# Cross-attention and quantised FFN: scores issued by two groups at a time, a deeper pipeline, and one bank for the values' product

## The edit

TensorE's step is split into two halves of two groups: the bias matmuls of both column groups come first, then the row and column scores of one group and of the other. The column scores are those of the batch before (row group g runs beside column group g + 1 or g - 1), and have four banks instead of three. o has one bank, in whose other half it is turned; the product with the values follows two steps behind the row scores instead of one, turning and division three steps behind, y six, and its maximum eight. VectorE divides between the first and the second row maximum of a step, and normalises q and takes the first layernorm's statistics at its end, a step earlier than they were. GpSimd pads the values a step later, keeps two sets of the second layernorm's scale and shift, and no longer clears the 32 unused partitions of h's last chunk; instead the quantised weights' padding is cleared once, and the gate and up matmuls and what reads them run on all 128 partitions.

```diff
--- before.py
+++ after.py
...
-        o_ps = [psum[:, 6 + n, 0:2 * S] for n in range(2)]
+        col_scores = [psum[:, n, :] for n in (1, 4, 5, 6)]
+        o_ps = psum[:, 7, 0:2 * S]
+        turned_ps = psum[:, 7, 2 * S:4 * S]
         w_turn = psum[:, 0, :].bitcast(BF16)[:, 0:2 * NCH * P].rearrange("p (u c i) -> p u c i", u=2, c=NCH)
...
+        def exchanged(n):
+            return n + 1 - 2 * (n % 2)
...
-        LEAD, LAG = 3, 4
-        FILL = 8
+        LEAD, LAG = 3, 8
         WEIGHTS = 12
...
-        WARM = {-2: (8, 0, 0, 0), -1: (12, 0, 0, 0), 0: (0, 2, 2, 3), 1: (2, 2, 1, 1)}
+        WARM = {-2: (8, 0), -1: (12, 0), 0: (2, 5), 1: (4, 2)}
...
+                    wait_load(pool, ctx_here, jv)
+                    wait(pool, pv_done, v - 1)
+                    vp = v_pad[:, pv].rearrange("k (u s) w -> k u s w", s=2)
+                    for s in range(2):
+                        pool.tensor_tensor(
+                            vp[:, :, s, s * DK:(s + 1) * DK],
+                            ctx_sb[:, v, :].rearrange("k (u s d) -> k u s d", s=2, d=DK)[:, :, s, :],
+                            ones_tile[:, 0:D // 2].rearrange("k (u d) -> k u d", d=DK), ALU.mult).then_inc(v_padded, 1)
+                if exists(ja, pa, NB):
                     pool.wait_ge(q_hi, a + 1)
...
-                if FILL <= b < FILL + NBLK:
-                    pool.wait_ge(q_lo, min(a + 1, NB))
-                    pool.memset(h[CH[-1]:P, b - FILL, NCH - 1, :], 0.0).then_inc(h_filled, 1)
-                    pool.wait_ge(h_filled, b - FILL + 1)
...
-                if pa == 0:
-                    rstd_of(ja + 1)
+                if b == WEIGHTS + 10:
+                    pool.wait_ge(gu_prep, 5)
+                    pool.wait_ge(q_lo, a + 1)
+                    pool.wait_ge(x1_done, r + 1)
+                    pool.memset(gu_q[CH[-1]:P, :, NCH - 1, :], 0.0).then_inc(pad_cleared, 1)
+                    pool.wait_ge(pad_cleared, 1)
+                m = (b - 5) // 2
...
+                if b % 2 == 1 and 0 <= m < NB // 2:
+                    pool.wait_ge(stats2, m + 1)
+                    pool.tensor_scalar(ve2[:, :], bn2[:, m % 2, 2:6:3], 1.0 / D, EPS, ALU.mult,
+                                       ALU.add).then_inc(var2, 1)
+                    wait(pool, rstd2_done, 2 * m)
+                    pool.tensor_scalar(neg_mean2[:, :], bn2[:, m % 2, 1:5:3], -1.0, 0.0, ALU.mult,
+                                       ALU.add).then_inc(var2, 1)
+                    pool.wait_ge(var2, 2 * m + 2)
+                    wait(pool, y_done, 2 * (m - 1))
+                    pool.tensor_tensor(rstd2[:, m % 2, :], ve2[:, :], minus_half[:, :], ALU.pow).then_inc(rstd2_done, 1)
+                    pool.wait_ge(rstd2_done, 2 * m + 1)
+                    pool.tensor_tensor(shift2[:, m % 2, :], neg_mean2[:, :], rstd2[:, m % 2, :], ALU.mult).then_inc(rstd2_done, 1)
+                if norm_pair(b) is not None:
+                    rstd_of(norm_pair(b))
             rstd_of(0)
             for_batches(pool, step)
...
-                        act.wait_ge(col_scored, cb + 1)
-                        wait(act, pv_done, number(jb, pb) - 1)
-                        act.activation(probs[:, pb, (g + 1) % NG, :], col_scores[cb % 3], ACT.Exp,
+                o = b - 3
+                e = b - 6
+                def exponential(n):
+                    s = NG * (b - 1) + n
+                    c = exchanged(s)
+                    if 1 <= b <= NB:
+                        act.wait_ge(col_scored, s + 1)
+                        wait(act, pv_done, b - 2)
+                        act.activation(probs[:, (b - 1) % 2, c % NG, :], col_scores[s % 4], ACT.Exp,
                                        scale=SCALE).then_inc(exped, 1)
-                jo, po = later(j, p, -2)
-                o = number(jo, po)
-                if exists(jo, po, NB):
+                if 0 <= o < NB:
                     act.wait_ge(pv_done, o + 1)
                     wait(act, r_turned, o)
...
-                exponential(0)
                 if exists(ja, pa, NB):
                     wait_load(act, ctx_here, ja)
                     wait_stack(act, k_stacked, a - PBUF)
...
                 if exists(ja, pa, NB):
                     act.wait_ge(q_normed, a + 1)
@@ -519,14 +531,12 @@
                         ACT.Copy).then_inc(q_hi, 1)
                 exponential(2)
...
-                    act.activation(y[:, e, :], x1[:, e, :], ACT.Identity, scale=rstd2[:, pe_:pe_ + 1],
-                                   bias=shift2[:, pe_:pe_ + 1]).then_inc(y_done, 1)
-                if is_batch(j, p, WEIGHTS + 2):
+                if 0 <= e < NB:
+                    m = e // 2
+                    act.wait_ge(rstd2_done, 2 * m + 2)
+                    act.activation(y[:, e, :], x1[:, e, :], ACT.Identity, scale=rstd2[:, m % 2, e % 2:e % 2 + 1],
+                                   bias=shift2[:, m % 2, e % 2:e % 2 + 1]).then_inc(y_done, 1)
+                if b == WEIGHTS + 2:
...
             def step(j, p):
                 b = number(j, p)
-                j1, p1 = later(j, p, 1)
-                jm, pm = later(j, p, -1)
-                m = number(jm, pm)
-                jo, po = later(j, p, -2)
-                o = number(jo, po)
-                for g in range(NG):
-                    group = slice(ROWS * g, ROWS * (g + 1))
-                    if isinstance(j, int) and b in WARM:
-                        warm(WARM[b][g], psum[:, 7, :])
-                    js, ps = later(j, p, 0 if g >= 3 else -1)
-                    gs = (g + 1) % NG
-                    cs = NG * number(js, ps) + gs
-                    rows_now = exists(j, p, NB)
-                    cols_now = exists(js, ps, NB)
-                    bank = col_scores[cs % 3]
-                    if cols_now:
-                        pe.wait_ge(maxed, cs + 1)
-                        wait(pe, exped, cs - 2)
+                for half in range(2):
+                    if b in WARM:
+                        warm(WARM[b][half], psum[:, 7, :])
+                    rows = [NG * b + 2 * half + n for n in range(2)] if 0 <= b < NB else []
+                    place = NG * (b - 1) + 2 * half
+                    places = [place, place + 1] if 1 <= b <= NB else []
+                    for s in places:
+                        c = exchanged(s)
+                        pe.wait_ge(maxed, c + 1)
+                        wait(pe, exped, s - 3)
                         for t in range(NT):
-                            pe.matmul(bank[:, t * S:(t + 1) * S], neg_max[:, gs, t:t + 1].to_broadcast([P, P]),
+                            pe.matmul(col_scores[s % 4][:, t * S:(t + 1) * S],
+                                      neg_max[:, c % NG, t:t + 1].to_broadcast([P, P]),
                                       ident_b[:, :], start=(t == 0), stop=False, skip_group_check=True)
-                    if rows_now:
-                        if g == 0:
-                            wait_stack(pe, k_stacked, b)
-                            wait_stack(pe, q_stacked, b)
-                        wait(pe, maxed, NG * b + g - 2)
-                    def row(t):
-                        return pe.matmul(row_scores[(NG * b + g) % 3][:, t * S:(t + 1) * S], q_stack[group, b % STACKS, t, :],
-                                         k_stack[group, b % STACKS, t, :], start=True, stop=True)
-                    def col(t):
-                        rows_of = slice(ROWS * gs, ROWS * (gs + 1))
-                        return pe.matmul(bank[:, t * S:(t + 1) * S], k_stack[rows_of, number(js, ps) % STACKS, t, :],
-                                         q_stack[rows_of, number(js, ps) % STACKS, t, :], start=False, stop=(t == NT - 1),
-                                         skip_group_check=True)
-                    for t in range(NT):
-                        if rows_now:
-                            scored = row(t)
-                            if t == NT - 1:
-                                scored.then_inc(row_scored, 1)
-                        if cols_now:
-                            turned = col(t)
-                            if t == NT - 1:
-                                turned.then_inc(col_scored, 1)
-                    if g == 3 and exists(jm, pm, NB):
+                    if rows and half == 0:
+                        wait_stack(pe, k_stacked, b)
+                        wait_stack(pe, q_stacked, b)
+                    for n in range(2):
+                        if rows:
+                            wait(pe, maxed, rows[n] - 2)
+                        for t in range(NT):
+                            if rows:
+                                r = rows[n]
+                                group = slice(ROWS * (r % NG), ROWS * (r % NG + 1))
+                                scored = pe.matmul(row_scores[r % 3][:, t * S:(t + 1) * S],
+                                                   q_stack[group, b % STACKS, t, :],
```

(181 more changed lines are left out.)

10 lines of the change are left out of this document (1 added, 9 removed).

## The program it belongs to

```
x, ctx: (32, 128, 128) f32;  16 heads of 8;  I = 352
x = x + attention(layernorm(x), k=ctx, v=ctx)        # softmax(q k^T / sqrt(8)) v
x = x + ffn(layernorm(x))
ffn(x): xq   = fake_quant(x,  sigmoid(clip_x) * max|x| / 127)       # max over the whole tensor
        h    = silu(xq Wg^T) * (xq Wu^T)                            # Wg, Wu, Wd fake-quantised by row
        out  = fake_quant(h, sigmoid(clip_down) * max|h| / 127) Wd^T
```

## The kernel as it stood

| | before |
|---|---|
| runs | 207.92, 208.68, 208.82 us; median 208.68 us |
| profiled execution | 207.71 us, span 205.9 us |
| busy | PE 174.3, VectorE (DVE) 168.8, ScalarE (ACT) 149.6, GpSimd (POOL) 138.2 us |
| row maxima, line 832 | 128 of 685 ns; 15.5 us of idle VectorE ahead of them |
| exponentials, line 486 | 128 of 596 ns |
| copy of o, line 494 | 32, median 383 ns, the first at 18.1 us and the last at 148.7 us |
| matmuls that turn o, line 668 | 64 of 300 ns; 7.8 us of idle ahead, waiting for the copy |
| reciprocal and division, lines 864 and 869 | 249 and 292 ns (mean between 40 and 120 us) |
| clearing h, line 403 | 8 of 519 ns on GpSimd |

### Profiler output for the unedited kernel

The page is one execution under the profiler, slowest core; times in us unless marked ns, Lnnn a source line. Parts: engine busy times, 40 slices in busy tenths (PEclk is TensorE's granted clock), DMA queues, the critical chain, the costliest instruction groups (busy, mean ns, idle before and its releaser), DMA issues.

```text
span 205.9 us, 7539 instructions
## 1 busy us (share of the span) xinstructions
PE 174.3 (85%) x2886; PEld 117.0 (57%) x2886; DVE 168.8 (82%) x348; ACT 149.6 (73%) x311; POOL 138.2 (67%) x300
## 2 busy tenths in 40 slices
PE   4999999998979879899999999999978767485750
PEld 1357776675657647676676677767744232134640
DVE  3388898988958997999999999879442999996893
ACT  3338779787575959688797797787867999817930
POOL 7856598787877797797897877645421676501782
PEclk9999999999979999999999999999999999998596
DMA  4455576495853445344754434410000000000355
GB/s 140 89 127 118 117 115 121 83 131 90 120 130 66 92 81 104 89 94 109 80 107 102 88 71 56 79 31 2 3 0 0 3 0 0 0 0 3 97 159 153
DMA packets 48979, 15.71 MB, mean 76 GB/s; under 512 B 35824, under 2 KB 48944, under 8 KB 48944
## 3 DMA queue, kind: packets, MB, share of 16 engines
q1 hardware_dynamic: 48944, 15.23, 37.5%
HBM read 4.74 MB, written 2.10 MB: 33 GB/s over the span
## 4 chain that ended last, share of the span: by engine, by line
PE 38%; issue 17%; ACT 17%; POOL 16%; DVE 7%; SPq 2%; DMA 1%; ACTq 0%; POOLq 0%; DVEq 0%
PE psum L632 8%; PE psum L660 8%; PE psum L623 8%; PE psum L679 7%; ACT ctx_sb L554 4%; POOL rstd L415 4%; PE psum L668 3%; POOL q_parts L396 3%; ACT q_parts L516 2%; DVE hq L942 2%; ACT o_sb L494 2%; ACT probs L486 2%; ACT hi L577 2%; POOL h L403 1%; DVE h L918 1%
## 5 line engine op out<-in xcount | busy, mean ns | idle before, releaser
L832 DVE TENSOR_REDUCE neg_max<-psum 128x4 bf16<-128x512 f32 x128 | 87.0, 685 | 15.5 <-PE psum L632 15.1
L486 ACT ACTIVATE probs<-psum 128x512 f32<-128x512 f32 x128 | 74.6, 596 | 8.8 <-PE psum L637 7.5
L623 PE MATMUL psum<-ident_b,neg_max 128*128 128x128 bf16 x512 | 50.8, 222 | 0.0
L637 PE MATMUL psum<-q_stack,k_stack 32*128 32x128 f16 x512 | 50.4, 217 | 0.0
L632 PE MATMUL psum<-k_stack,q_stack 32*128 32x128 f16 x512 | 50.4, 217 | 0.0
L623 PEld LDWEIGHTS psum<-ident_b,neg_max 128*128 128x128 bf16 x512 | 32.1, 98 | 14.1 <-issue 6.1
L632 PEld LDWEIGHTS psum<-k_stack,q_stack 32*128 32x128 f16 x512 | 28.4, 93 | 14.4 <-issue 1.5
L660 PE MATMUL psum<-probs,v_pad 128*32 128x128 f32 x1024 | 35.5, 280 | 0.0
L390 POOL TENSOR_TENSOR k_parts<-ctx_sb,k_parts 128x256 f16<-128x256 f32 x32 | 21.4, 668 | 14.7 <-ACT k_parts L508 14.6
L527 ACT ACTIVATE y<-x,shift,rstd 128x128 f32<-128x128 f32 x32 | 15.9, 500 | 21.0 <-POOL shift L417 21.0
L637 PEld LDWEIGHTS psum<-q_stack,k_stack 32*128 32x128 f16 x512 | 28.4, 93 | 0.3
(11 more groups left out here) (85 smaller groups left out, 255.0 us busy)
## 6 DMA issues: line engine op xcount, KB each, us to landing
x_sb<-in_x_dram SPq DMA_DIRECT2D x16, 128.0 KB, 2.4
ctx_sb<-in_ctx_dram SPq DMA_DIRECT2D x16, 128.0 KB, 2.5
out_dram<-x SPq DMA_DIRECT2D x8, 256.0 KB, 2.3
k_stack<-k_parts SPq DMA_TRANSPOSE x32, 2.6
q_stack<-q_parts SPq DMA_TRANSPOSE x32, 2.7
w_dn<-in_L_ffn_w_down_dram SPq DMA_DIRECT2D x1, 176.0 KB, 4.4
w_gu<-in_L_ffn_w_gate_dram SPq DMA_DIRECT2D x1, 128.0 KB, 3.1
w_gu<-in_L_ffn_w_up_dram SPq DMA_DIRECT2D x1, 128.0 KB, 3.6
```

What stands on the lines that cost most here:

```text
L486: act.activation(probs[:, pb, (g + 1) % NG, :], col_scores[cb % 3], ACT.Exp, scale=SCALE).then_inc(exped, 1)
L623: pe.matmul(bank[:, t * S:(t + 1) * S], neg_max[:, gs, t:t + 1].to_broadcast([P, P]), ident_b[:, :], start=(t == 0), stop=False, skip_grou ...
L637: return pe.matmul(bank[:, t * S:(t + 1) * S], k_stack[rows_of, number(js, ps) % STACKS, t, :], q_stack[rows_of, number(js, ps) % STACKS, ...
L832: dve.tensor_reduce(neg_max[:, g, :], row_scores[(NG * b + g) % 3].rearrange("q (t k) -> q t k", t=NT), AX.X, ALU.max, negate=True).then_i ...
```

## Forecast, written ahead of the run

The prediction took VectorE to bound the attention step of about 4.2 us. From 208.7 us it took 6.3 us of stalls and added 1.7 us of drain, giving 204.1 us; it predicted 204.0 us, range 199.5 to 208.5 us.

## Measured

Change in run time: -4.2%.

The kernel took 199.42 us (median of 198.50 to 200.29) against 208.59 us before on the same chip: a ratio of 0.958, 95% interval [0.954, 0.963], or 9.2 us less, where 204.0 us, 4.7 us less, was forecast. A ratio with an interval is estimated over the runs of both kernels and can differ by some thousandths from the quotient of two medians. On the chip of the last two experiments two of the eight runs of the kernel before (211.77 and 228.12 us) were slow ones, and its median over the other six is 209.47 us. The profiled execution's span fell from 205.9 to 197.6 us.

What follows compares the result with a forecast made beforehand.

Steps and rivals of the forecast that it cites:

- one source: ScalarE's 14.1 us wait for GpSimd's shift before writing y, a source of VectorE's stalls; should all but vanish.
- VectorE's own work: In the attention pipeline VectorE's work does not shrink, so VectorE stays the bound.
- The stalls: VectorE's 8.4 us of stalls from other engines between 40 and 120 us; three quarters, 6.3 us, should go.
- the drain: Behind the last row maximum: one more group of 0.66 us and one value product of 1.08 us, 1.7 us together.
- The FFN: The FFN part of the kernel was to stay as it is.
- The pairing: Two groups together halve TensorE's eight bias/score switches of a step, at 0.09 us each: about 0.36 us less on TensorE.
- The rival: One o bank closes a loop across three engines, 0.1 us over the 4.2 us step: 213.6 us; slower by over 0.5%: 0.13.

Runs made afterwards that it cites:

- the last two experiments: Kernel before with y one step later, scale and shift in two sets: 199.41 us; the same also without the clears of h: 200.74 us.

## Afterwards

### Why the direction was right and the size came out at half

The forecast was 204.0 us, with 199.5 to 208.5 us as the range; the measured 199.42 us lies at the range's lower edge.

**The main cause.** ScalarE no longer waits, in each second step, for the second layernorm's shift that GpSimd works out in that same step. With y one step later and its scale and shift in two sets, and nothing else changed, the old kernel took 199.41 us instead of 209.47 us, ratio 0.957; the full change has 0.958. That wait was 21.0 us before, 2.7 us after the change and 1.5 us with y later alone. Put the other way round, moving y one step earlier in the changed kernel, with the clears of h in both kernels, brought 201.36 us to 223.81 us.

**The wait was found, its weight was not.** The prediction named this wait, 14.1 us between 40 and 120 us, as "one source" and said that it would all but vanish, which held. It was treated as one stall among others, though, and not as part of a loop with a period of its own: copy of o on ScalarE, turning, scores and value product on TensorE, exponentials and q's high parts on ScalarE, q's low parts and the shift on GpSimd, and y ahead of the next such copy. The trace before had the period in the copies of o: 101.68 and 109.83 us, 8.15 us for two steps. TensorE, the busiest engine there, needs only 3.9 us for one step: with y later alone it is busy 126.42 of 127.60 us, at 3.95 us a step. So the prediction's reading that VectorE bounds the step was wrong for the kernel before, where the loop did; VectorE was busy 38.10 of 40 us between 80 and 120 us and TensorE 38.19.

**The step of the sum that failed is VectorE's own work, put at no change.** The prediction took three quarters of VectorE's idle time between 40 and 120 us, 8.4 us, and so 6.3 us, and said that VectorE's own work does not shrink. The stalls were sized nearly right: in that stretch 8.4 - 1.9 = 6.5 us went, and in the whole part with the row maxima 5.5 us (14.5 to 9.0 us). But that part, from 10 us to the last row maximum, fell by 9.9 us, from 135.3 to 125.4 us, and the other 4.4 us are VectorE's busy time in it (120.79 to 116.41 us). Of these, 1.1 us only moved into the drain, the stretch behind the last row maximum, where VectorE is busy 4.4 instead of 3.3 us; over the whole execution it is busy 165.9 instead of 168.8 us. The row maxima show where time was saved: all 128 cover 87.0 us before and 81.9 us after at almost the same single duration, 685 and 681 ns. Three in a row with no other operation between them take 1.88 us together, not 2.04, as starts and ends overlap in the records. With y later alone VectorE's busy time stayed, at 120.92 us, and the whole gain of that part came from its idle time, 14.5 to 6.7 us.

**The drain was seen, and was a little longer.** It was put at 1.7 us, one group and one value product; from the last row maximum to the last maximum of y it took 11.0 instead of 8.7 us, 2.3 us more. With y later alone it stayed at 8.7 us. The FFN, put at no change, gave 0.6 us.

**The pairing works as sized and earns little.** Issuing the biases of two groups together halves TensorE's switches between biases and scores. That was put at 0.36 us a step; two groups take 1.10 instead of 1.32 us, so 0.44 us a step. The Trainium skill says in "TensorEngine Tiling (Array Packing)", Key Properties, that changing the tiling mode drains TensorE. The traces here are in line with that, at 0.11 us a switch between biases over 128 partitions and scores over 32. Undoing the pairing alone in the changed kernel cost 3.3 us. Yet the whole change is no faster than y later alone, whose TensorE keeps all its switches. In the profiles the row maxima's part is 2.2 us shorter than with y later alone (125.4 and 127.6 us), and the drain is 2.3 us longer. Two things keep the first number small. Between 80 and 120 us VectorE is busy 39.53 of 40 us in the changed kernel and 39.55 us with y later alone, so by these shares VectorE sets the step there whatever TensorE needs, and what TensorE saves, busy 36.52 instead of 39.65 us, is idle time and not gain; only near the end do steps of 3.65 us come. And one step takes 6.92 us, near 35 us: TensorE idles for 1.79 us until q's transposing transfer lands at 33.22 us, 4.62 us behind its issue, and then runs at half its clock for a while.

**The clears cost on the loop; off it the runs do not agree.** Leaving the eight clears out of the old kernel gained 3.1 us, ratio 0.984; leaving them out where y was already a step later changed 199.41 to 200.74 us, no gain. Putting them back into the changed kernel gave the same span in the profile, 197.7 and 197.6 us, but a ratio of 0.971 instead of 0.958, some 2.6 us; this difference stays unexplained.

**The rival was real but did not come.** One bank for o closes a second loop, value product, copy, turning and division, and the prediction feared 213.6 us from it. In the changed kernel TensorE waits for the division 5.5 us in all, in 13 waits of at most 0.8 us. With y a step earlier, and the clears back, TensorE's turning waits 20.7 us for the copy between 20 and 160 us, and the kernel took 223.81 us; that both loops share the copy of o fits this, but no run changed the bank alone.

What stays open: why the transposing transfers of k and q are late for one step in the changed kernel and in most of its variants, and not in the old kernel with y later alone, and how much the pairing would pay without that wait and with less work on VectorE.

### What to carry to other kernels

When an engine's wait repeats in each second step, look for the loop that closes through it: follow the wait's releaser to what released that, until the first engine and line come back, and read its period from one operation's starts. A cheap cure is to let the consumer use a value that is a step old, with a second buffer for it; here that was worth the whole of a change many times its size. When it opens, look for the engines that are nearly full next: here TensorE and VectorE were both at 39.6 of 40 us, so relieving TensorE alone paid little. Put no term of a sum at nothing without a row for it, the busy time of the engine that is to stay the bound included, and test the smallest part of a large change alone before believing in the others.

### What the runs showed of the hardware

A wait of TensorE can cost more than its own length. In the kernel after, TensorE idled for 1.79 us until 33.31 us, and between 34 and 38 us it ran mostly at the lower of its two clocks, 1.2 instead of 2.4 GHz: the mean granted clock of those two windows is 0.55 and 0.60. The windows view of that kernel (the column before the last two is the granted clock):

```profile
33.00:34.00 1.00, 0.69 (x17) 0.61 (x18) 0.27 (x1) 0.24 (x1) 1.00 (x3) 1.00 0.58 120
34.00:36.00 2.00, 2.00 (x26) 1.63 (x26) 1.77 (x5) 1.40 (x4) 1.11 (x4) 0.55 0.56 127
36.00:38.00 2.00, 2.00 (x40) 1.59 (x37) 1.60 (x4) 1.28 (x4) 0.53 (x3) 0.60 0.87 159
38.00:40.00 2.00, 2.00 (x44) 1.68 (x43) 1.19 (x4) 1.81 (x5) 1.89 (x4) 1.00 0.31 55
```

The value product in that stretch took 1.82 us instead of 1.08 us. Not each such wait was followed by that: the same came behind 1.82 us of idle TensorE in the changed kernel with the pairing undone and behind 1.19 us in the old kernel with y later and no clears, but not behind 1.12 us in the changed kernel with the clears put back. In the changed kernel with the clears back and y a step earlier, whose TensorE idles in each pair of steps, the mean granted clock was 0.91 over the whole execution.
